# Two row buffers instead of three in the second phase of a graph attention layer

## What was changed

The third pair of row buffers is gone. Pair j uses buffer j % 2. The load of pair 2 from the start of the phase is gone too. In odd pair j the queue stores pair p = j-3, waits until its two stores have landed and loads pair p+2 into the same buffer, then does the same with p = j-2. The conditions under which VectorE, ScalarE and the stores use a buffer keep their form, with 2 in place of 3.

```diff
--- before.py
+++ after.py
@@ -89,8 +89,7 @@
               place("u2", [P, 3, H], f32, 136 * KIB)]
         vop = place("vop", [P, 7, 2, H], f32r, 144 * KIB)
         rows = [[place("rows0_0", [P, D], f32, 176 * KIB), place("rows0_1", [P, D], f32, 180 * KIB)],
-                [place("rows1_0", [P, D], f32, 200 * KIB), place("rows1_1", [P, D], f32, 204 * KIB)],
-                [place("rows2_0", [P, D], f32, 172 * KIB), place("rows2_1", [P, D], f32, 214 * KIB)]]
+                [place("rows1_0", [P, D], f32, 200 * KIB), place("rows1_1", [P, D], f32, 204 * KIB)]]
         v21s = [place("v21_0", [P, H], f32, 184 * KIB), place("v21_1", [P, H], f32, 142 * KIB)]
 
         at = place("at", [P, 2, 2, NODES], f32, 212 * KIB)
@@ -157,8 +156,8 @@
         added = [sem(f"added{b}") for b in range(4)]
         half_set, idle_set = sem("half_set"), sem("idle_set")
         at_loaded = [sem(f"at_loaded{n}") for n in range(2)]
-        rows_loaded = [[sem(f"rows_loaded{n}_{a}") for a in range(2)] for n in range(3)]
-        rows_stored = [[sem(f"rows_stored{n}_{a}") for a in range(2)] for n in range(3)]
+        rows_loaded = [[sem(f"rows_loaded{n}_{a}") for a in range(2)] for n in range(2)]
+        rows_stored = [[sem(f"rows_stored{n}_{a}") for a in range(2)] for n in range(2)]
         stats_done, aggregated, var_ready = sem("stats_done"), sem("aggregated"), sem("var_ready")
         rstd_ready, shift_ready, normed = sem("rstd_ready"), sem("shift_ready"), sem("normed")
         half_normed = sem("half_normed")
@@ -322,12 +321,12 @@
             def load_rows(j):
                 for a in range(2):
                     g, t = row_tile(j, a)
-                    sp.dma_start(rows[j % 3][a][:, :], x[g, t]).then_inc(rows_loaded[j % 3][a], 16)
+                    sp.dma_start(rows[j % 2][a][:, :], x[g, t]).then_inc(rows_loaded[j % 2][a], 16)
 
             def store_rows(j, a):
                 g, t = row_tile(j, a)
                 sp.wait_ge(normed, rank(j, a))
-                sp.dma_start(out[g, t], rows[j % 3][a][:, :]).then_inc(rows_stored[j % 3][a], 16)
+                sp.dma_start(out[g, t], rows[j % 2][a][:, :]).then_inc(rows_stored[j % 2][a], 16)
 
             def load_at(j):
                 s, t = j // TILES, j % TILES
@@ -354,7 +353,6 @@
                     sp.wait_ge(wv_lo, 7)
                     load_rows(1)
                     load_at(1)
-                    load_rows(2)
                 elif j >= 2 and j % 2 == 0:
                     sp.wait_ge(attended[C21], j)
                     sp.wait_ge(attended[C12], j)
@@ -366,10 +364,10 @@
                     for p in (j - 3, j - 2):
                         store_rows(p, 0)
                         store_rows(p, 1)
-                        if p + 3 < PAIRS:
-                            for a in range(2):
-                                sp.wait_ge(rows_stored[p % 3][a], 16 * (p // 3 + 1))
-                            load_rows(p + 3)
+
+                        for a in range(2):
+                            sp.wait_ge(rows_stored[p % 2][a], 16 * (p // 2 + 1))
+                        load_rows(p + 2)
             store_rows(PAIRS - 2, 0)
             store_rows(PAIRS - 2, 1)
             store_rows(PAIRS - 1, 1)
@@ -380,10 +378,10 @@
             sp.dma_start(out[g, t, :, H:], rows[1][0][:, H:]).then_inc(rows_stored[1][0], 16)
 
             sp.wait_ge(attn_stored, 16 * SGS)
-            for n in range(3):
+            for n in range(2):
                 for a in range(2):
-                    tiles = len(range(n, PAIRS, 3))
-                    sp.wait_ge(rows_stored[n][a], 16 * (tiles + 1 if (n, a) == ((PAIRS - 1) % 3, 0) else tiles))
+                    tiles = len(range(n, PAIRS, 2))
+                    sp.wait_ge(rows_stored[n][a], 16 * (tiles + 1 if (n, a) == ((PAIRS - 1) % 2, 0) else tiles))
 
 
         @block.tensor
@@ -769,7 +767,7 @@
 
             def normalise(j, a):
                 act.wait_ge(shift_ready, rank(j, a))
-                r = rows[j % 3][a][:, :]
+                r = rows[j % 2][a][:, :]
                 nc.scalar.activation(r, r, ACT.Identity, bias=shift[:, j % 2, a:a + 1],
                                      scale=rstd[:, j % 2, a:a + 1]).then_inc(normed, 1)
 
@@ -1094,11 +1092,11 @@
 
             def block_of_rows(j, b):
                 a, h = b // 2, b % 2
-                return rows[j % 3][a][:, h * H:(h + 1) * H]
+                return rows[j % 2][a][:, h * H:(h + 1) * H]
 
             def residual_add(j, b):
                 a, r = b // 2, block_of_rows(j, b)
-                dve.wait_ge(rows_loaded[j % 3][a], 16 * (j // 3 + 1))
+                dve.wait_ge(rows_loaded[j % 2][a], 16 * (j // 2 + 1))
                 dve.wait_ge(attended[b], j + 1)
                 add(r, psum[:, attend_bank(j, b), :], r).then_inc(added[b], 1)
```

## The program it belongs to

```python
output = jnp.einsum('bni,io->bno', feature, weight)
q = jnp.einsum('bni,io->bno', feature, wq)
k = jnp.einsum('bni,io->bno', feature, wk)
alpha = jnp.einsum('bno,bmo->bnm', q, k)
alpha = jnp.maximum(alpha, 0.0) * (graph != 0).astype(alpha.dtype)
alpha = jax.nn.softmax(alpha, axis=1)
return jnp.einsum('bnm,bmo->bno', alpha, output)
# the layer: x = layernorm(x + the above)
```

## Baseline

| What | Value |
|---|---|
| time, median of 3 runs | 1438.68 us (1438.64 to 1438.91) |
| the profiled execution: its time, its span | 1439.06 us, 1437.3 us |
| TensorE matmuls (PE) busy | 1426.9 us, 99% of the span |
| VectorE (DVE) busy | 898.1 us, 62% |
| ScalarE (ACT) busy | 548.2 us, 38% |
| GpSimd (POOL) busy | 398.0 us, 28% |
| share of PE in the chain that ended last | 99% |
| rows<-x, issue to landing, median, whole kernel | 4.5 us, 512 KB each |
| out<-rows, issue to landing, median, whole kernel | 4.3 us, 512 KB each |
| transfers of rows after 1370 us, issue to landing, min/median/max | 2.7/3.1/5.4 us |

### Profiler output for the unedited kernel

The page is one execution under the profiler, slowest core; times in us unless marked ns, Lnnn a source line. Parts: engine busy times, 40 slices in busy tenths (PEclk is TensorE's granted clock), DMA queues, the critical chain, the costliest instruction groups (busy, mean ns, idle before and its releaser), DMA issues.

```text
span 1437.3 us, 21042 instructions
## 1 busy us (share of the span) xinstructions
PE 1426.9 (99%) x8280; PEld 1151.6 (80%) x8280; DVE 898.1 (62%) x1328; ACT 548.2 (38%) x851; POOL 398.0 (28%) x296
## 2 busy tenths in 40 slices
PE   9999999999999999999999999999999999999997
PEld 7888888888888888888888777787777778777775
DVE  7986363644536364453787766666776666677665
ACT  5645131332413233241353343444434344443433
POOL 0004040220404022040454332342333234243321
PEclk9999999999999999999999999999999999999999
DMA  8100310303131030313434245553444555444443
GB/s 293 66 1 30 117 46 1 132 30 118 45 112 50 2 132 30 118 45 104 147 90 127 83 131 179 178 178 129 144 139 133 179 178 172 129 148 142 131 150 147
DMA packets 137842, 161.82 MB, mean 113 GB/s; under 512 B 83856, under 2 KB 85904, under 8 KB 137744
## 3 DMA queue, kind: packets, MB, share of 16 engines
q1 hardware_dynamic: 137744, 160.47, 33.9%
HBM read 124.78 MB, written 35.65 MB: 112 GB/s over the span
## 4 chain that ended last, share of the span: by engine, by line
PE 99%; DMA 0%; ACT 0%; issue 0%; DVE 0%; SPq 0%; DVEq 0%
PE psum L393 30%; PE psum L394 30%; PE psum L395 30%; PE psum L466 4%; PE psum L495 4%; DMA wb<-wk_t 0%; ACT rows L773 0%; SPq L254 0%; ACT rows L840 0%; DVE rows L849 0%; DVE mr L846 0%; ACT mr L635 0%; SPq L257 0%; DVE shift L1121 0%; DVE stats L1107 0%
## 5 line engine op out<-in xcount | busy, mean ns | idle before, releaser
L393 PE MATMUL psum<-mc,vop 128*128 128x512 f32 x896 | 351.0, 392 | 0.0
L393 PE MATMUL psum<-op,mc 128*128 128x512 f32 x896 | 349.5, 390 | 0.0
L394 PE MATMUL psum<-mc,vop 128*128 128x512 f32 x896 | 349.1, 390 | 0.0
L395 PE MATMUL psum<-op,mc 128*128 128x512 f32 x896 | 348.6, 389 | 0.0
L394 PE MATMUL psum<-op,mc 128*128 128x512 f32 x896 | 348.6, 389 | 0.0
L395 PE MATMUL psum<-mc,vop 128*128 128x512 f32 x896 | 348.6, 389 | 0.0
L1237 POOL TENSOR_TENSOR op_raw<-xr 128x512 f32<-128x512 f32 x64 | 98.9, 1578 | 537.4 <-PE psum L395 537.4
L393 PEld LDWEIGHTS psum<-mc,vop 128*128 128x128 f32 x896 | 168.2, 188 | 48.9 <-issue 13.8
L395 PEld LDWEIGHTS psum<-mc,vop 128*128 128x128 f32 x896 | 168.2, 188 | 35.3
L393 PEld LDWEIGHTS psum<-op,mc 128*128 128x128 f32 x896 | 168.2, 188 | 35.2
L395 PEld LDWEIGHTS psum<-op,mc 128*128 128x128 f32 x896 | 168.2, 188 | 34.9
(11 more groups left out here) (83 smaller groups left out, 1517.6 us busy)
## 6 DMA issues: line engine op xcount, KB each, us to landing
xr<-x_t SPq DMA_DIRECT2D x128, 256.0 KB, 5.5
rows<-x SPq DMA_DIRECT2D x64, 512.0 KB, 4.5
out<-rows SPq DMA_DIRECT2D x63, 512.0 KB, 4.3
xp<-x_t SPq DMA_DIRECT2D x64, 256.0 KB, 3.1
xp<-x_t SPq DMA_DIRECT2D x128, 128.0 KB, 3.6
t_raw<-x_t SPq DMA_DIRECT2D x28, 256.0 KB, 3.2
wa<-wq_t SPq DMA_DIRECT2D x16, 256.0 KB, 6.9
wb<-wk_t SPq DMA_DIRECT2D x16, 256.0 KB, 6.9
```

What stands on the lines that cost most here:

```text
L393: nc.tensor.matmul(dst, left[0], right[0], start=first, stop=False, skip_group_check=chain)
L394: nc.tensor.matmul(dst, left[0], right[1], start=False, stop=False, skip_group_check=chain)
L395: return nc.tensor.matmul(dst, left[1], right[0], start=False, stop=last, skip_group_check=chain)
```

## Timing with the edit

Slower: a run takes 0.61% more time than it did.

The changed kernel takes 1447.15 us (median of 4 runs, 1446.54 to 1448.39) against 1438.66 us (4 runs, 1438.51 to 1438.91). The ratio is 1.0061, with a 95% interval of 1.0048 to 1.0073: 8.5 us slower.

The account below looks back on a forecast made before the run. The prediction took the kernel as bound by TensorE, its matmuls busy 99% of the span. Only the last pair's stop added time: 1438.7 + 5.4 = 1444.1 us, range 1442.3 to 1446.8.

Parts of the forecast that it names:

- Regular pairs cost nothing: In a regular odd pair the second fetch, issued at 1381.5 us, lands by 1386, some 5 us to spare: no cost.
- The late rows of pair 30 are absorbed: In the last pair, rows 30 land about 1413 us, their add starts at 1413.2; up to about 1 us more is absorbed.
- way to 1447 us: Larger outcome: a late pair 30 delays normalising pair 29 and with it rows 31; no separate chance given.
- The load of pair 31 and its way to TensorE: Last pair: rows 31, fetched after pair 29's stores land, come about 6 us late; through VectorE's order TensorE stands 5.4 us.
- All that follows "moves" by the same amount: Behind TensorE's stop, three matmuls of the last product, last attends, normalisation and stores all move by 5.4 us.

## Looking back

### Why the prediction missed by a term

**Main cause of the outcome.** The kernel ends 8.5 us later (1447.15 against 1438.66 us) because pair 31, the last, now uses the buffer of pair 29: its rows can only be loaded when the stores of pair 29 have landed, VectorE waits 6.07 us for them, and TensorE waits for an addition that stands behind in VectorE's order. In the profiled execution TensorE stood for 5.85 us, and its work behind the stop took 1.93 us more, with the granted clock at half. With that one pair given a buffer of its own, and two buffers for all others, the kernel took 1438.55 us against 1438.83 before; with three buffers and only this load put off, it took 1446.30 us. So without that late load there is no loss, and by itself it brings 7.5 us of the 8.5.

**Regular pairs cost nothing: right.** The prediction said that in a regular pair the later of the two loads lands several us before VectorE wants it. All three of VectorE's waits for rows lie in the last pair, and with that pair alone given its own buffer there was no loss. The median landing of a row load is 4.5 us in both profiles.

**The late rows of pair 30 are absorbed: right.** The prediction had them land about when VectorE wants them, with room for about 1 us more. VectorE waited 1.50 and 0.71 us for them where 1.33 us was idle anyway, its four adds ended 0.7 us later (1416.34 against 1415.66 us), and the next shift came at 1418.21 against 1418.38 us: the 0.77 us of idle time that stood ahead of the addition before it had taken this up. The prediction's way to 1447 us, that a late pair 30 delays the normalising of pair 29, did not happen, though the time came out there: ScalarE normalised the second tile of pair 29 from 1420.67 us on, and from 1420.98 before.

**The load of pair 31 and its way to TensorE: the path right, its times in part by luck.** The prediction had the last store of pair 29 landing at 1425.3 us, the first rows of pair 31 at 1428.4 to 1429, the addition that TensorE waits for from 1429.9, and the attends (TensorE's products of the weights and the values) 5.4 us late. It was 1424.6, 1428.64, 1429.98, and 5.61 us. Errors offset each other: the store went out 0.3 us earlier in this execution and took 2.7 us and not 3.1, the load took 4.0 and not 3.1. The 3.1 us was a median over loads and stores together; the two row loads issued at 1409.82 us in the kernel before landed in a median of 4.1 us. With the first add of pair 31 moved behind the additions that TensorE waits for, and the load as late, the kernel took 1443.23 us: VectorE's order had passed the lateness on to TensorE. Of the 8.5 us, 4.1 went with the stop; the 4.4 us that stayed are VectorE's own late work, 1.05 us of it a second wait for the transfer.

**All that follows "moves" by the same amount: wrong, the step that failed.** The prediction added 5.4 us to the time and took the attends, the last matmuls and the rest at their old durations, so it put the price of a lower clock at nothing. But while TensorE stood for 5.85 us, its granted clock fell from 1.00 to 0.50, and the stretch from the start of the attends to the end of the last product's three matmuls took 4.76 us instead of 2.83. That term is 1.93 us, and with the 5.61 it makes the 7.54 us of the profiled execution. With 24 matmuls filling the stop the clock stayed at 1.00, that stretch took 2.83 us again, and the time fell to 1444.81 us, 0.7 us above the forecast of 1444.1. With the term the forecast would have been 1446.0 us; the profiled execution took 1446.54, and what is left up to the median of 1447.15 is not explained by a trace.

The Trainium skill says, in "TensorE: Matmul & The Clock Gate", section "What's actually happening", that the array's clock has two states, 1.2 and 2.4 GHz, set by how busy the engine has lately been. The trace agrees, with 0.50 and 1.00 and averages between only where a stretch spans a change. The same page, in "HAM oscillation — how this bites in real kernels", describes waits for a DMA after which the next matmuls start at the lower rate. The trace agrees, with VectorE between the transfer and TensorE: the eight matmuls of the attends took 3.68 us behind the stop, and 1.93 us where the stop was filled.

**What stays open: 0.6 us between the profiled execution and the median.** The medians differ by 1.0 us more than the profiled executions. Of this 0.4 us lies before the change, in a profiled execution slower than its median, and 0.6 us after it: the profiled run was the fastest of its four (1446.54 us, up to 1448.39). The slowest one has a mean granted clock of 0.994, the profiled one 0.997; with three buffers and the one late load the slowest, 1448.12 us, has 0.994 too and the fastest, 1445.82 us, 0.997. In the run with the stop filled all four have 0.998 or 0.999 and lie within 1.0 us. That points to a lower clock that lasts longer in some executions. The order is not strict, though (1447.30 us at 0.997, 1447.01 us at 0.995), and those executions left no trace, so it is argued and not shown.

### What to carry to other kernels

A buffer less is free where the load has a whole regular round to come back in, and is paid where the order changes: here at the last pair, which wants its rows within the same round. Look there for the transfer that ends last, and for what stands behind its consumer in the engine's order; the wait itself was VectorE's, the price was TensorE's. When a change makes TensorE stand for some us, price the work behind the stop by rows at either clock and not at its old duration.

### What the runs showed of the hardware

- The granted clock fell to 0.50 just before 1428 us, TensorE having stood since 1424.90 us, and the eight matmuls of 64x512 behind the stop were spread over 3.68 us instead of 1.93: each showed 1057 ns (median) instead of 589.
- The clock was back at 1.00 from 1434.8 us on, while the last product's three matmuls ran; the last attends took 1.09 us at either kernel. In the kernel with three buffers and one late load, it came back between 1433 and 1433.5 us, and the first attends took 3.30 us behind a stop of 5.92 us: nearly the same stop does not cost the same twice.
- From 1370 us on, loads and stores of rows together landed in a median of 3.1 us before the change and 3.7 us after it, with a maximum of 7.6 instead of 5.4 us. In the changed kernel the two loads of pair 30 (512 KB each, from 1409.45 us, the stores ahead of them landed and none issued until 1419.67) landed in a median of 4.1 us, the two loads of pair 31, with two stores issued right behind them, in 5.0 us, and these two stores in 7.3 us.
